# The first step's front of a delta-attention kernel: k projected first, v behind the sums of squares of k

### Which function is being tuned?

```python
def short_conv(x, w):                      # 4 taps, causal, per channel
    xp = jnp.pad(x, ((0, 0), (K - 1, 0), (0, 0)))
    return silu(sum(xp[:, j:j + T, :] * w[None, None, :, j] for j in range(K)))
...
q = short_conv(hidden_states @ Wq, conv_q_w)
k = short_conv(hidden_states @ Wk, conv_k_w)
v = short_conv(hidden_states @ Wv, conv_v_w)
g = (hidden_states @ Wfa @ Wfb).reshape(B, T, H, D)
g = -jnp.exp(A_log) * jax.nn.softplus(g + dt_bias.reshape(1, 1, H, D))
beta = jax.nn.sigmoid(hidden_states @ Wb)
q = l2norm(q) * D ** (-0.5)
k = l2norm(k)
# scan over tokens:
#   S = S * exp(g_t);  u = (v_t - k_t S) * beta_t;  S = S + k_t u;  o_t = q_t S
go = (hidden_states @ Wga @ Wgb).reshape(B, T, H, D)
o = rmsnorm(o, o_norm_w) * jax.nn.sigmoid(go)
return o.reshape(B, T, H * D) @ Wo
```

### What was edited?

In step 0 alone, PE now makes beta for the rows, projects k, then the low-rank inputs fa and ga and beta by token, then q, the decay input, the sums of squares of k, v and the output gate. k and q swap their halves of psB; the sums of squares go into k's half. ScalarE and VectorE follow that order: k's SiLU and square run before the softplus, the norm of k right behind the softplus, the decays before q's SiLU. The first half of v's convolution stands between the norm and the decayed k, the second half behind the decayed q and the diagonal. The transposes of v (front_rows) stand behind step 1's decay projection. Counts of the semaphores follow, by the new qkv_count. No operation is added or removed, and steps 1 to 3 keep their order.

```diff
--- before.py
+++ after.py
@@ -54,7 +54,12 @@
 
 def proj_count(s, j):
 
-    return 5 * s + ((1, 2, 3, 0, 4) if s else (0, 2, 3, 1, 4))[j] + 1
+    return 5 * s + ((1, 2, 3, 0, 4) if s else (1, 0, 3, 2, 4))[j] + 1
+
+
+def qkv_count(s, j):
+
+    return 3 * s + (j if s else (1, 0, 2)[j])
 
 
 def hT_count(n, half):
@@ -198,7 +203,7 @@
 
 
             if s == 0:
-                return (psB[:, 0:PAIR], psB[:, PAIR:2 * PAIR], pairs[1], pairs[0], psB[:, 0:PAIR])[j]
+                return (psB[:, PAIR:2 * PAIR], psB[:, 0:PAIR], pairs[1], pairs[0], psB[:, PAIR:2 * PAIR])[j]
             return pairs[(1, 0, 1, 0, 1)[j]]
 
         bank = [psB[:, 512 * n:512 * n + 512] for n in range(4)]
@@ -605,11 +610,6 @@
             silus()
             act.wait_ge(beta_mm, 1)
             nc.scalar.activation(beta16[:, :], blank[2][0:HEADS, 0:T], ACT.Tanh, scale=0.5).then_inc(beta_th, 1)
-            nc.scalar.activation(betaT[:, :, :], blank[3][:, 0:2 * HEADS].rearrange("p (i h) -> p h i", i=2),
-                                 ACT.Tanh, scale=0.5).then_inc(beta_th, 1)
-            for j, dst in enumerate((faT, gaT)):
-                act.wait_ge(fg_done, j + 1)
-                nc.scalar.activation(dst[:, :], blank[j][:, 0:T], ACT.Copy).then_inc(fg_ev, 1)
 
             def tap(s, j, dst, halves=(0, 1)):
 
@@ -617,17 +617,17 @@
                     if g // 2 not in halves:
                         continue
                     if g == 0:
-                        act.wait_ge(proj_half, 3 * s + j + 1)
+                        act.wait_ge(proj_half, qkv_count(s, j) + 1)
                     if g == G // 2:
                         act.wait_ge(proj_done, proj_count(s, j))
                     nc.scalar.activation(of_head(dst, g), of_head(proj_ps(s, j), g), ACT.Copy,
                                          scale=par[:, head(s, g), 4 * j + 3:4 * j + 4]).then_inc(tap_done, 1)
 
             def silu(s, j, dst, square=None):
-                act.wait_ge(conv_done, 3 * s + j + 1)
+                act.wait_ge(conv_done, qkv_count(s, j) + 1)
                 nc.scalar.activation(dst, dst, ACT.Silu).then_inc(silu_done, 1)
                 if square is not None:
-                    act.wait_ge(silu_done, 3 * s + j + 1)
+                    act.wait_ge(silu_done, qkv_count(s, j) + 1)
                     if j == 0 and s > 1:
                         act.wait_ge(sso_done, s - 1)
                     nc.scalar.activation(square, dst, ACT.Square, scale=(1.0, math.sqrt(KDA_EPS) * DH)[j == 0]
@@ -635,7 +635,7 @@
 
             def rnorm(s, dst):
                 act.wait_ge(ss_done, s + 1)
-                nc.scalar.activation(dst, pairs[0], ACT.Ln, bias=c_kda_eps).then_inc(ln_read, 1)
+                nc.scalar.activation(dst, pairs[0] if s else psB[:, 0:PAIR], ACT.Ln, bias=c_kda_eps).then_inc(ln_read, 1)
                 act.wait_ge(ln_read, s + 1)
                 nc.scalar.activation(dst, dst, ACT.Exp, scale=-0.5).then_inc(rs_done, 1)
 
@@ -765,19 +765,24 @@
                 nc.scalar.activation(so, so, ACT.Exp, scale=-0.5).then_inc(ro_done, 1)
 
             act.wait_ge(par_step, PATH_LINKS + 4)
+            tap(0, 1, kc)
+            for j, dst in enumerate((faT, gaT)):
+                act.wait_ge(fg_done, j + 1)
+                nc.scalar.activation(dst[:, :], blank[j][:, 0:T], ACT.Copy).then_inc(fg_ev, 1)
+            act.wait_ge(beta_mm, 2)
+            nc.scalar.activation(betaT[:, :, :], blank[3][:, 0:2 * HEADS].rearrange("p (i h) -> p h i", i=2),
+                                 ACT.Tanh, scale=0.5).then_inc(beta_th, 1)
+            silu(0, 1, kc, rk)
             tap(0, 0, qc)
             softplus(0)
-            tap(0, 1, kc)
+            rnorm(0, rk)
+            tap(0, 2, vc, (0,))
+            front_late(0)
             silus()
             silu(0, 0, qc, q_sq[0])
-            tap(0, 2, vc)
-            silu(0, 1, kc, rk)
-            logs()
-            front_late(0)
-            rnorm(0, rk)
-            silus()
+            tap(0, 2, vc, (1,))
+            output_gate(0)
             silu(0, 2, vc)
-            output_gate(0)
             for s in range(1, STEPS + 1):
                 if s > 1:
                     finish_norm(s - 2)
@@ -996,10 +1001,8 @@
 
             ffn0_dve(0)
             norm(N_KDA)
-            dve.wait_ge(beta_th, 2)
+            dve.wait_ge(beta_th, 1)
             nc.vector.tensor_scalar(beta16[:, :], beta16[:, :], -0.5, -0.5, ALU.mult, ALU.add).then_inc(beta_half, 1)
-            nc.vector.tensor_scalar(betaT[:, :, :], betaT[:, :, :], 0.5, 0.5, ALU.mult, ALU.add).then_inc(betaT_done, 1)
-            dve.wait_ge(betaT_done, 1)
 
 
             CONV_AT = ((), ((0, 0),), ((0, 1), (1, 0)), ((1, 1), (2, 0)), ((2, 1),), (), ())
@@ -1011,10 +1014,10 @@
                     for g in (2 * half, 2 * half + 1):
                         w = par[:, head(s, g), 4 * j + 3 - shift:4 * j + 4 - shift]
                         y, src = of_head(dst, g), of_head(proj_ps(s, j), g)
-                        done = 2 * G * (3 * s + j) + 4 * half
+                        done = 2 * G * qkv_count(s, j) + 4 * half
                         if shift == 1:
 
-                            dve.wait_ge(tap_done, G * (3 * s + j) + 2 * (g // 2) + 2)
+                            dve.wait_ge(tap_done, G * qkv_count(s, j) + 2 * (g // 2) + 2)
                         else:
                             dve.wait_ge(cv_step, done + 2 * (shift - 2) + g % 2 + 1)
                         ins = nc.vector.scalar_tensor_tensor(y[:, shift:], src[:, 0:T - shift], w, y[:, shift:],
@@ -1040,7 +1043,7 @@
 
             def front_decayed(s):
                 dve.wait_ge(qk_done, s + 1)
-                dve.wait_ge(silu_done, 3 * s + 1)
+                dve.wait_ge(silu_done, qkv_count(s, 0) + 1)
                 dve.wait_ge(ab_done, s + 1)
                 if s > 0:
                     dve.wait_ge(r_done, s)
@@ -1166,14 +1169,19 @@
 
             dve.wait_ge(par_step, PATH_LINKS + 4)
             dve.wait_ge(s_masks, 64)
-            for j in range(3):
-                for half in range(2):
-                    front_conv(0, j, half)
-                if j == 0:
-                    front_softplus(0)
+            for half in range(2):
+                front_conv(0, 1, half)
+            dve.wait_ge(beta_th, 2)
+            nc.vector.tensor_scalar(betaT[:, :, :], betaT[:, :, :], 0.5, 0.5, ALU.mult, ALU.add).then_inc(betaT_done, 1)
+            for half in range(2):
+                front_conv(0, 0, half)
+            front_softplus(0)
             front_norms(0)
+            front_conv(0, 2, 0)
             front_decayed(0)
             front_diagonal(0)
+            front_conv(0, 2, 1)
+            dve.wait_ge(betaT_done, 1)
             for s in range(1, STEPS + 1):
                 for l in range(LEVELS):
                     back_level(s - 1, l)
@@ -1403,19 +1411,20 @@
             pe.wait_ge(hT_done, hT_count(N_KDA, 1))
 
             for k in range(KT):
-                mm(blank[2][0:HEADS, 0:T], w_x[:, k, 2 * DH:2 * DH + HEADS], hT[:, k, :], start=(k == 0), stop=(k == KT - 1))
-            for i in range(T // P):
-                for k in range(KT):
-                    last = mm(blank[3][:, HEADS * i:HEADS * i + HEADS], hT[:, k, P * i:P * i + P],
-                              w_x[:, k, 2 * DH:2 * DH + HEADS], start=(k == 0), stop=(k == KT - 1))
+                last = mm(blank[2][0:HEADS, 0:T], w_x[:, k, 2 * DH:2 * DH + HEADS], hT[:, k, :], start=(k == 0), stop=(k == KT - 1))
             last.then_inc(beta_mm, 1)
-            for j in range(2):
-                for k in range(KT):
-                    last = mm(blank[j][:, 0:T], w_x[:, k, DH * j:DH * j + DH], hT[:, k, :], start=(k == 0), stop=(k == KT - 1))
-                last.then_inc(fg_done, 1)
-            pe.wait_ge(beta_th, 2)
-            pe.wait_ge(fg_ev, 2)
-            pe.wait_ge(s_slot, 16)
+
+            def low_rank_inputs():
+
+                for j in range(2):
+                    for k in range(KT):
+                        last = mm(blank[j][:, 0:T], w_x[:, k, DH * j:DH * j + DH], hT[:, k, :], start=(k == 0), stop=(k == KT - 1))
+                    last.then_inc(fg_done, 1)
+                for i in range(T // P):
+                    for k in range(KT):
+                        last = mm(blank[3][:, HEADS * i:HEADS * i + HEADS], hT[:, k, P * i:P * i + P],
+                                  w_x[:, k, 2 * DH:2 * DH + HEADS], start=(k == 0), stop=(k == KT - 1))
+                last.then_inc(beta_mm, 1)
 
             def project(s, j, heads=range(G)):
                 dst = proj_ps(s, j)
@@ -1435,10 +1444,10 @@
                 if heads[-1] == G - 1:
                     last.then_inc(proj_done, 1)
 
-            def sum_squares(src):
+            def sum_squares(src, dst=pairs[0]):
                 for half in range(2):
                     t = slice(512 * half, 512 * half + 512)
-                    last = mm(pairs[0][:, t], ones[:, :], src[:, t], start=True, stop=True)
```

(27 more changed lines are left out.)

### Where does the old version spend its time?

How to read it: one execution, slowest core, us unless ns; L and a number is a source line. 1 busy time by engine, 2 the same in 40 slices (tenths; PEclk the granted TensorE clock), 3 DMA queues, 4 the chain that set the end, 5 groups by cost and what they waited for, 6 DMA issues and landing times.

```text
span 436.2 us, 13494 instructions; the slowest of 8 cores (420.5 to 436.2 us)
## 1 busy us (share of the span) xinstructions
PE 357.0 (82%) x6056; PEld 291.3 (67%) x6056; DVE 223.8 (51%) x446; ACT 194.1 (45%) x370; POOL 115.4 (26%) x147
## 2 busy tenths in 40 slices
PE   4899879759789998797898879756797778799767
PEld 4888867538657867476776567535676567687667
DVE  0846224969983579951689832635521422311511
ACT  3613435976636357435286362120123486412631
POOL 0141022035337045461145351233640000000100
PEclk9988778858988899898999898785589999988989
DMA  7990007850000900000300001800000000000000
GB/s 221 309 330 23 2 0 174 308 195 3 5 4 2 279 14 4 3 3 2 98 3 5 3 2 28 311 2 6 5 1 2 0 2 0 2 0 0 2 0 14
DMA packets 6425, 25.78 MB, mean 59 GB/s; under 512 B 2384, under 2 KB 2912, under 8 KB 4960
## 3 DMA queue, kind: packets, MB, share of 16 engines
q1 hardware_dynamic: 6368, 24.92, 17.8%
HBM read 24.77 MB, written 0.15 MB: 57 GB/s over the span
## 4 chain that ended last, share of the span: by engine, by line
PE 54%; DVE 20%; ACT 16%; issue 5%; DMA 4%; SPq 2%; DVEq 0%
DVE arena L1020 7%; PE psB L1296 6%; PE psA L1722 6%; DVE arena L1112 4%; PE psA L1515 4%; DMA arena<-ent_wT_dram 4%; PE psB L1709 3%; PE psA L1441 2%; PE psA L1434 2%; PE psB L1545 2%; PE psA L1319 2%; PE psB L1537 2%; PE psB L1641 2%; PE psA L1503 2%; PE psB L1303 2%
## 5 line engine op out<-in xcount | busy, mean ns | idle before, releaser
L463 POOL TENSOR_TENSOR arena<-arena 128x512 f32<-128x512 f32 (+1 forms) x28 | 31.3, 1118 | 111.2 <-PE psB L1537 91.7
L1020 DVE SCALAR_TENSOR_TENSOR arena<-psA,par,arena 128x255 f32<-128x255 f32 (+2 forms) x120 | 47.8, 472 | 0.0
L1112 DVE TENSOR_TENSOR arena<-arena 128x1024 f32<-128x1024 f32 (+1 forms) x28 | 43.6, 1558 | 0.1
L1427 PE MATMUL psA<-hT,slots 128*128 128x256 f32 x160 | 40.3, 396 | 1.4 <-DVE arena L1020 1.4
L1427 PEld LDWEIGHTS psA<-hT,slots 128*128 128x128 f32 x160 | 29.4, 193 | 5.6 <-DVE arena L1020 1.7
L728 ACT ACTIVATE arena<-psB 128x128 f32<-128x128 f32 (+2 forms) x24 | 8.3, 347 | 44.7 <-PE psB L1562 34.5
L1537 PE MATMUL psB<-arena 128*32 128x32 f32 x1280 | 17.8, 208 | 10.2 <-issue 4.1
L1537 PEld LDWEIGHTS psB<-arena 128*32 128x32 f32 x1280 | 14.9, 119 | 16.6 <-issue 8.4
L1562 PEld LDWEIGHTS psB<-arena 32*32 32x32 f32 x1024 | 11.5, 114 | 17.5 <-DVE arena L1088 10.3
L877 DVE SCALAR_TENSOR_TENSOR hT<-psB,bias,rstd 128x128 f32<-128x128 f32 x32 | 9.6, 346 | 26.3 <-ACT rstd L557 26.2
L623 ACT ACTIVATE arena<-psA,par 128x256 f32<-128x256 f32 x40 | 16.6, 469 | 12.4 <-PE psA L1427 12.2
(11 more groups left out here) (231 smaller groups left out, 798.5 us busy)
## 6 DMA issues: line engine op xcount, KB each, us to landing
slots<-head_w_dram SPq DMA_DIRECT2D x4, 2048.0 KB, 13.8
arena<-ent_pw_dram SPq DMA_DIRECT2D x2, 1024.0 KB, 12.1
arena<-ent_wT_dram SPq DMA_DIRECT2D x2, 1024.0 KB, 14.2
arena<-beta_rows SPq DMA_DIRECT2D x4, 512.0 KB, 6.0
wo_slot<-wo_dram SPq DMA_DIRECT2D x4, 512.0 KB, 6.1
slots<-w_gu_dram SPq DMA_DIRECT2D x1, 2048.0 KB, 12.9
w_at<-w_at_dram SPq DMA_DIRECT2D x1, 1280.0 KB, 16.0
arena<-path_w_dram SPq DMA_DIRECT2D x2, 512.0 KB, 14.2
```

Of the source, the lines that this page charges most:

```text
L463: nc.gpsimd.tensor_tensor(ks, ks, dsel.broadcast_to(list(ks.shape)), ALU.mult).then_inc(ks_done, 1)
L1020: ins = nc.vector.scalar_tensor_tensor(y[:, shift:], src[:, 0:T - shift], w, y[:, shift:], ALU.mult, ALU.add)
L1112: nc.vector.tensor_tensor(kp, kp, dm, ALU.mult).then_inc(upd_done, 1)
L1427: last = mm(of_head(dst, g), slot[:, off + DH * k:off + DH * k + DH], hT[:, k, :], start=(k == 0), stop=(k == KT - 1))
```

### What were the times without the change?

| what | value |
|---|---|
| time, median of 3 runs | 438.9 us (436.58 to 442.85) |
| the profiled execution | 437.95 us |
| span of its slowest core | 436.2 us (cores 420.5 to 436.2) |
| PE busy | 357.0 us (82%) |
| DVE busy | 223.8 us (51%) |
| ACT busy | 194.1 us (45%) |
| POOL busy | 115.4 us (26%) |
| chain that ended last | PE 54%, DVE 20%, ACT 16% |

### What did the forecast say?

The first front was taken as a serial chain through ACT, DVE and PE: 4.4 us earlier, some given back by v's second half, a gain of 3 to 3.7 us. Predicted 435.4 us, 430.5 to 440.0 in 8 of 10 cases.

### Did it help?

Run time went down by 3.3%.

The changed kernel takes 424.89 us (422.44 to 432.6) against 438.44 us before (436.58 to 442.85): a ratio of 0.967, 95% interval 0.9619 to 0.972, about 14 us faster. The profiled execution took 422.44 us, the span of its slowest core is 420.7 us. The predicted 435.4 us, with 430.5 to 440.0 us, lies above it.

A forecast was written before the change was run, and what follows sets the result against it.

The forecast's parts named there:

- The front: First front of step 0: k first takes its convolution and norm off the late chain, decayed k and q 4.4 us earlier.
- the low-rank products: PE in the first front: cost 3.47 us, the eviction of the second still standing ahead of q's start.
- The softplus on VectorE: First front, decay input: moves later, its softplus ending near 82 where it had ended at 79.0.
- the decayed q: End of the first front: decayed k and q take 2.5 us more, ending at 90.8 against 95.2.
- the norm and the decays behind the softplus: First front: norm of k at 84 without the table load at 85.88, decays at 86.
- The give-back: Second half of v's convolution, 2.3 us, stands in DVE's list ahead of level 0's masked copy, returning some gain.
- step 1's softplus on VectorE: Step 0, on DVE: waits for DVE's own list instead of ACT, coming at 101.5 to 102.5 against 105.25.
- Level 0's masked copy: Level 0 on DVE, behind v's second half: expected at 93.5 against 96.51, 3 us earlier.
- From there everything runs as before: Everything behind step 1's softplus on DVE: runs as before, leaving a total gain of 3 to 3.7 us.

### Why was the prediction wrong?

The forecast was 3 to 3.7 us gained, 435.4 us; 424.89 us was measured against 438.44 us before. The main cause of the measured outcome is two gains that add up: the front is 5.7 us shorter because k goes first (33.1 to 27.4 us from the first beta product to level 0), and step 0 is 3.6 us shorter, mainly because v's transposes left their place ahead of step 1's decay projection (57.14 to 53.56 us from level 0 to the next step's level 0). With cores at like clocks (a mean of 0.87 or more) that is 9.3 us of the 10.1 us by which a core got faster (428.0 to 417.9 us).

**The front: the mechanism held, a term was mis-sized.** The prediction said that k's convolution leaves its wait behind the softplus, that the norm follows the softplus without a table load between, and that level 0 comes 4.4 us earlier. It came 4.7 to 6.4 us earlier. The term that failed is the low-rank products: the only time named for them was the 3.47 us that they had on the profiled core. There the granted clock was 0.50 from 63.2 to 66.6 us; put behind k's projection they took 1.89 us at 1.00 (before, then after; the clock stands third from the end):

```profile
61.50:67.10 5.60, 5.52 (x20) 3.92 (x20) 0.37 (x2) 1.58 (x4) 2.42 (x4) 0.70 0.01 3
```

```profile
67.00:77.00 10.00, 10.00 (x49) 8.35 (x48) 6.80 (x18) 6.83 (x13) 1.31 (x2) 1.00 0.68 174
```

The softplus on VectorE, foreseen to end at 82 us or 20.5 us behind the first beta product, ended 19.3 us behind it. That is 1.2 of the 1.9 us by which the decayed q came earlier than foreseen on that core; the other 0.7 us came with the norm and the decays behind the softplus. Where the kernel before had the high clock there already, on four cores, its front took 32.1 to 32.6 us and the gain was 4.7 to 5.2 us, near the forecast; on the four cores with the low clock it took 33.8 us. Elsewhere PE's clock is not what made the front: with PE kept at 1.00 through the first front by products of no use, q still first, it took 32.3 us on the five cores that held that clock throughout. On cores at a mean clock of 0.87 or more all kernels with k first had 27.4 to 28.2 us, all with q first 32.1 to 34.3 us.

**The give-back failed, and in its direction.** The prediction let the second half of v's convolution, 2.3 us in front of level 0's copy, cost more than a microsecond: step 1's softplus on VectorE should have come 10.5 us or more behind level 0, where it had come 9.9. It came 8.9. Level 0's masked copy was late as foreseen (2.5 us behind level 0's first product instead of 1.1), but what stands behind it was shorter: the updates (VectorE's products of the decayed k and q with the decays, one at each level) and the copy of x (VectorE's masked copy into the running inverse). VectorE and GpSimd before, then after (timeline: start, length):

```profile
99.07 1.28 DVE L1118 COPY_PREDICATED arena<-mask_n,arena 128x128 f32<-128x128 int32 x1
...
102.61 1.89 DVE L1112 TENSOR_TENSOR arena<-arena 128x1024 f32<-128x1024 f32 x1
```

```profile
98.02 2.02 POOL L465 TENSOR_TENSOR arena<-arena 128x512 f32<-128x512 f32 x1
```

```profile
90.92 2.42 DVE L1023 SCALAR_TENSOR_TENSOR arena<-psA,par,arena 128x255 f32<-128x255 f32 x6
...
93.77 1.73 DVE L1115 TENSOR_TENSOR arena<-arena 128x1024 f32<-128x1024 f32 x1
95.42 0.44 DVE L1121 COPY_PREDICATED arena<-mask_n,arena 128x128 f32<-128x128 int32 x1
```

```profile
91.92 1.51 POOL L468 TENSOR_TENSOR arena<-arena 128x512 f32<-128x512 f32 x1 [3.81 <-PE psB L1549]
93.37 1.05 POOL L470 TENSOR_TENSOR arena<-arena 128x512 f32<-128x512 f32 x1
```

Before, GpSimd's product of 98.02 and the copy of x lay over each other and took 2.02 and 1.28 us; after, GpSimd's first product of level 0 had run beside the half convolution, which reads PSUM, and GpSimd's second product and the copy of x took 1.05 and 0.44. With the half convolution put back ahead of the decayed k and q, its ScalarE copies with it, the copy of x took 1.28 us again, and front and step 0 took 0.7 us more each; the 0.7 us in step 0 are less than cores differ by (52.7 to 55.0 us). So the late half paid for its place.

**"From there everything runs as before" failed, and this was the larger miss.** The softplus of step 1 was the last thing that the prediction followed; what came behind was taken as shifted whole. But the transposes had stood ahead of step 1's decay projection on PE, and with them gone ScalarE's part of the softplus started 5.0 us behind level 0 instead of 6.0. VectorE, which had waited 0.75 us for it (0.29 us after), reached its third update, at level 2, before GpSimd's product of step 1's decays with beta started:

```profile
104.69 1.18 DVE L1115 TENSOR_TENSOR arena<-arena 128x1024 f32<-128x1024 f32 x1
```

```profile
105.05 3.04 POOL L433 TENSOR_TENSOR arena<-arena 128x1024 f32<-128x1024 f32 x1 [0.62 <-ACT arena L702]
```

Before the change it was the other way round:

```profile
109.54 2.35 POOL L428 TENSOR_TENSOR arena<-arena 128x1024 f32<-128x1024 f32 x1 [0.62 <-ACT arena L702]
```

```profile
110.33 2.64 DVE L1112 TENSOR_TENSOR arena<-arena 128x1024 f32<-128x1024 f32 x1
```

There the product started 0.8 us ahead of the update, kept its 2.35 us, and the update took 2.64 us, up to 1.08 us behind the product's end. After the change the update started 0.4 us ahead, kept its 1.18 us, and the product took 3.04 us, on an engine with time to spare (GpSimd is busy for 27% of the span). Behind the long update PE waited longer: from the update's start to the sums of squares of step 1 it idled 3.7 to 4.3 us before and 1.6 to 2.0 us after, by core. The sums of squares ran at the low clock for the most part on all eight cores before, and on two after, so that a short update makes the high clock likely but not sure (chain of waits of the slowest core, before and after):

```profile
124.44 3.53 PE psA L1441 x4
```

```profile
117.33 1.96 PE psA L1450 x4
```

That this is the cause was shown from both sides. With the transposes alone moved, on the kernel before, step 0 took 53.9 us. With the transposes alone put back, on the changed kernel, it took 59.1 us and the update 2.56 us; that is 2.0 us more than before the change, as v's SiLU, for which the transposes wait, comes later there. And with neither moved, but GpSimd's product held back until the update was done, it took 54.8 us with an update of 1.18 us. So about 2.3 of the 3.6 us are the overlap and the clock that falls behind it; that the rest is the earlier softplus and the shorter instructions ahead of the update is argued from the rows and was not tested by itself.

The Trainium skill has both halves of this in "SBUF — State Buffer": under "Who interferes with whom", that a VectorE instruction with two SBUF inputs contends with a GpSimd instruction that reads SBUF, and one with at most one SBUF input, outside its 2-port performance modes, does not; under "SBUF: two separate sides", that whichever starts first holds the shared ports for its whole instruction. The trace agrees: 2.64 us and 2.35 us when the product was first, 1.18 us and 3.04 us when the update was. The prediction named neither the update nor this product, and so took both lengths as they had been.

**What stays open.** The measured ratio is of the slowest core: about 14 us, against 10 us on a core at the usual clock. In the profiled executions the slowest core lay 7.8 us above the mean core before (436.2 against 428.4) and 5.0 us after (420.7 against 415.7), and 3.4 us of the mean core's 12.7 were won ahead of the front and behind step 0, where the order of the work is the same. The granted clock was low there for a shorter time (ahead of the front for 15.9 us before and 6.4 us after, means over cores, 0.81 counted as low). Whether the new order has a part in that, or the executions merely differed, no run here shows.

### What carries over to other kernels?

A move in one engine's list changes which of two engines comes first at a shared resource, so after the last wait that was followed, look at what the engines behind it overlap with: here 1.5 us in one VectorE instruction, and 2.3 us in all, hung on a start 0.8 us too late. A convolution that reads one operand from PSUM was good company for GpSimd work (six of its instructions took 2.42 us beside a 1.51 us product, and twelve 4.76 us with GpSimd idle), and a VectorE instruction with two SBUF inputs should start ahead of a GpSimd product that the critical path does not need, not behind it. In a serial front, put first the input with the longest chain (projection, convolution, square, sum, norm), and hide the small evacuations under it.

### What did the runs show of the hardware?

The granted clock of 0.81, between the levels of 1.2 and 2.4 GHz, came to all eight cores for 3.5 to 14 us in the first front of the kernel before, and to none in the changed kernel's profile. In the profiles of the experiments it came to none in the first front, to a pair of cores alone, or to all eight: with GpSimd's product held back it held there for 9.7 to 15.1 us on every core. In one execution of the kernel before with only the transposes moved late core 5 had it from 106 us on, and core 6 of the same die did not:

```profile
106.00:145.00 39.00, 35.65 (x930) 27.84 (x931) 31.13 (x64) 21.65 (x39) 20.95 (x25) 0.81 0.02 4
```

```profile
96.00:130.00 34.00, 30.63 (x977) 24.21 (x975) 29.83 (x64) 19.98 (x38) 18.39 (x24) 0.99 0.02 4
```

The Trainium skill, "TensorE: Matmul & The Clock Gate", Part 1, tells of a current limiter's clock of 13/16 that takes the whole die. The level agrees (0.81); that it takes the whole die does not hold here, by these two lines. On the pairs step 0 took 57.7 to 59.6 us in each of the three kernels with late transposes, against 53 to 55 us on the other cores.

Extra products in PE's idle time may not be free: with 24 of them in the three gaps of the first front, q first, level 0's 64 products stalled on their way on all eight cores (0.82 us of "issue" ahead of the last four in the timeline of core 0), and VectorE's copy behind them came 1.6 to 3.3 us behind the level's first product instead of 1.1. Level 0 then also ran at the clock of 1.00, where the kernel before and the changed one had 0.50, so whether the extra products or the clock brought the stall is not shown.
